# Two folds of VectorE moved from the ends of chunks to the middle of later chunks

**Profile.** One profiled execution on the slowest core, in us unless ns is written; L12 is line 12 of the kernel. 1 busy time (PEld: TensorE's weight loads), 2 busy tenths in 40 slices (PEclk: granted clock), 3 DMA queues, 4 the chain that ended last, 5 costly groups with the idle time before them and its releaser, 6 DMA issues.

```text
span 1193.7 us, 17611 instructions
## 1 busy us (share of the span) xinstructions
PE 1110.4 (93%) x4507; PEld 830.7 (70%) x4507; DVE 946.2 (79%) x2860; ACT 801.2 (67%) x2718; POOL 842.8 (71%) x951
## 2 busy tenths in 40 slices
PE   0059999999999999999999999999999999999998
PEld 0027777777777777777777667777777777777687
DVE  4027888889898989898888668888888888886787
ACT  5016767777777767777777567777677777775674
POOL 6754787788687887788688646887877884453354
PEclk9999999999999999999999999999999999999999
DMA  6256568764876568674876428765676757763342
GB/s 178 37 125 141 110 126 174 153 137 88 178 165 125 117 131 184 135 149 87 183 163 124 98 49 180 164 134 106 130 176 144 147 97 175 168 130 78 66 86 48
DMA packets 73708, 154.70 MB, mean 130 GB/s; under 512 B 14435, under 2 KB 27637, under 8 KB 73606
## 3 DMA queue, kind: packets, MB, share of 16 engines
q0 software_dynamic: 28272, 85.81, 40.6%
q1 hardware_dynamic: 45334, 67.77, 21.4%
HBM read 66.49 MB, written 3.81 MB: 59 GB/s over the span
## 4 chain that ended last, share of the span: by engine, by line
PE 81%; DVE 6%; issue 5%; DMA 2%; ACT 2%; SPq 2%; another core or an unknown queue 1%; DVEq 0%; ACTq 0%
PE bank L682 63%; PE l_acc L666 15%; DVE acc L548 3%; DMA z<-e_rows 2%; ACT prod L421 1%; PE misc L715 1%; PE misc L711 1%; DVE z L508 1%; DVE p2acc L566 0%; DMA e_rows<-e_t 0%; DVE t_sum L556 0%; DVE p L589 0%; DVE t_sum L560 0%; DVE p2l L602 0%
## 5 line engine op out<-in xcount | busy, mean ns | idle before, releaser
L421 ACT ACTIVATE prod<-bank,emb 128x128 f32<-128x128 f32 x2552 | 720.5, 376 | 305.5 <-PE bank L682 272.4
L548 DVE SCALAR_TENSOR_TENSOR acc<-bank,emb,acc 128x128 f32<-128x128 f32 x2184 | 613.3, 340 | 142.7 <-PE bank L682 124.7
L682 PE MATMUL bank<-w2h,x1h 128*128 128x512 f32 (+1 forms) x1280 | 535.4, 418 | 9.4 <-DVE acc L548 6.1
L682 PE MATMUL bank<-w2l,x1h 128*128 128x512 f32 (+1 forms) x1280 | 494.3, 386 | 0.0
L682 PE MATMUL bank<-w2h,x1l 128*128 128x512 f32 (+1 forms) x1280 | 467.0, 427 | 5.5 <-issue 3.8
L310 POOL DMA_INDIRECT emb<-tbl,idx x312 | 310.5, 995 | 82.2 <-issue 76.0
L682 PEld LDWEIGHTS bank<-w2h,x1h 128*128 128x128 f32 x1280 | 240.8, 188 | 107.6 <-issue 56.9
L682 PEld LDWEIGHTS bank<-w2h,x1l 128*128 128x128 f32 x1280 | 240.5, 188 | 89.8 <-issue 35.7
L330 POOL TENSOR_TENSOR tree<-prod 128x640 f32<-128x640 f32 x127 | 240.2, 1892 | 83.2 <-DMA prod<-prod 83.2
L682 PEld LDWEIGHTS bank<-w2l,x1h 128*128 128x128 f32 x1280 | 240.7, 188 | 61.5 <-issue 22.4
L321 POOL DMA_DIRECT2D prod<-prod x127 | 125.1, 985 | 173.7 <-ACT prod L421 171.5
(11 more groups left out here) (96 smaller groups left out, 289.3 us busy)
## 6 DMA issues: line engine op xcount, KB each, us to landing
prod<-prod POOLq DMA_DIRECT2D x127, 640.0 KB
z<-e_rows SPq DMA_DIRECT2D x160, 234.0 KB
z<-e_rows SPq DMA_DIRECT2D x192, 78.0 KB
emb<-tbl,idx POOLq DMA_INDIRECT x312
z<-e_rows SPq DMA_DIRECT2D x32, 156.0 KB
prod<-w_by_h SPq DMA_DIRECT2D x3, 832.0 KB
e_rows<-e_t SPq DMA_DIRECT2D x8, 256.0 KB
wt<-w_top SPq DMA_DIRECT2D x2, 512.0 KB
```

The source lines that it names most:

```text
L421: last = nc.scalar.activation(prod[:, ct % P_RING, i, n * S:(n + 1) * S], bank[:, (ct * NB + k) % RING, n * S:(n + 1) * S], ACT.Copy, scal ...
L548: nc.vector.scalar_tensor_tensor(dst, src, scale, dst if step else b2_row[:, :], ALU.mult, ALU.add).then_inc(v_step, 1)
L682: last = nc.tensor.matmul(out_bank[:, 0:b - a], x, w[:, a:b], start=(n == 0), stop=(n == 2))
```

**Timings so far.**

| | before |
|---|---|
| device time, median of 3 | 1197.61 us (1196.55 to 1199.03) |
| time of the profiled execution | 1195.75 us |
| its span | 1193.7 us |
| TensorE (PE) busy | 1110.4 us, 93% |
| VectorE (DVE) busy | 946.2 us, 79% |
| ScalarE (ACT) busy | 801.2 us, 67% |
| GpSimd (POOL) busy | 842.8 us, 71% |
| granted TensorE clock, mean | 0.997 |

**Computes.**

```python
def _cin_layer(x0, xk, W, b):
    out = jnp.einsum('bhd,bmd,shm->bsd', xk, x0, W) + b[None, :, None]
    return jax.nn.relu(out)
x1 = _cin_layer(x0, x0, W1, b1)        # x0 = e: B x 39 x 16
x2 = _cin_layer(x0, x1, W2, b2)        # W2: 128 x 128 x 39
p1 = x1.sum(axis=-1)                   # B x 128
p2 = x2.sum(axis=-1)                   # B x 128
z = jnp.concatenate([p1, p2], axis=-1)
h = jnp.maximum(jnp.concatenate([z, dense_ctx], axis=1) @ W_top1 + b_top1, 0.0)
h = jnp.maximum(h @ W_top2 + b_top2, 0.0)
y = h @ W_top3
```

**Patch.** With tiles of 4 chunks, p2 of a tile was folded after bank 36 of the chunk just behind the tile (c = 4, 8, ...). It is now folded after bank 23 of the chunk behind that one (c = 5, 9, 13, 21, 25), except for the two tiles that a batch of the tower needs at once (c = 16 and 28), which stay. p1 of a tile was folded after bank 37 of the chunk in which its last layer 1 is made (c = 2, 6, ...). It is now folded after bank 25 of the next chunk (c = 3, 7, ..., 27), except for the last tile, which stays. Nothing else is changed, and both folds are the same instructions as before.

```diff
@@ -58,12 +58,13 @@
 X1_AT = 27
 X1L_AT = 31
 P1_AT = 34
-P1_FOLD_AT = 38
+P1_FOLD_AT = 25
 LIFT_AT = (10, 15)
 LIFT_COPY_AT = (12, 17)
 REP_AT = 26
 MERGE_AT = (22, 27, 29)
 FOLD_AT = 36
+LATE_FOLD_AT = 24
 BATCHES = (range(0, 4), range(4, 7))
 BATCH_IN = (17, 29)
 MLP_AT = (2, 5, 9, 14, 19, 24, 30, 36)
@@ -629,11 +630,15 @@
                         make_x1l(f)
                     if f < CHUNKS and g == P1_AT:
                         sum_p1(f)
-                    if f < CHUNKS and f % CPT == CPT - 1 and g == P1_FOLD_AT:
-                        fold_p1(f // CPT)
+                    if f == CHUNKS - 1 and g == P1_AT + 4:
+                        fold_p1(TILES - 1)
+                    if f < CHUNKS and f and f % CPT == 0 and g == P1_FOLD_AT:
+                        fold_p1(f // CPT - 1)
                     if c >= 1 and g in MERGE_AT:
                         merge(c - 1, MERGE_AT.index(g))
-                    if c >= CPT and c % CPT == 0 and g == FOLD_AT:
+                    if c >= CPT and c % CPT == 0 and c + 1 in BATCH_IN and g == FOLD_AT:
+                        fold_p2(c // CPT - 1)
+                    if c >= CPT and c % CPT == 1 and c not in BATCH_IN and g == LATE_FOLD_AT:
                         fold_p2(c // CPT - 1)
             merge_last()
 
```

**Outcome.** The edit cost 0.78% of the run time.

| | before | after |
|---|---|---|
| median time, 9 runs each | 1196.12 us (1193.29 to 1199.03) | 1206.20 us (1199.80 to 1216.63) |
| time of the profiled execution | 1195.75 us | 1211.64 us |
| its span | 1193.7 us | 1209.8 us |
| PE, DVE, ACT, POOL busy | 1110.4, 946.2, 801.2, 842.8 us | 1118.8, 957.2, 800.2, 845.0 us |

The ratio is 1.0078 (95% interval 1.0049 to 1.0107): the change makes the kernel 0.8% slower, some 10 us. The runs also spread over 17 us where those of before spread over 6, and the profiled one is the second slowest of the nine, so its trace shows more of the effect than the median holds.

A forecast was written before the change was run, and what follows sets the result against it. TensorE, 93% busy, was taken to bound the loop. Nine held merge steps at 1.9 us (17 us) plus about 3 us net loss from lateness made about 20 us: 1217 us, range 1199 to 1228.

The forecast's parts named there:

- TensorE bounds the loop and loses what VectorE is late with: Loop: TensorE, 93% busy, issues layer-2 banks back to back, stopping only when VectorE or ScalarE frees one late.
- A moved p2 fold gains at most 0.4 us at its old place: Old p2 places: a fold of 1.07 us costs TensorE 0.4 us, so moving five gains at most 2 us.
- The p1 folds at the old place, said to cost hardly anything: Chunk's end: TensorE loses hardly anything behind a p1 fold, so moving it away gains hardly anything.
- The new places have no slack, since the first merge step is 3 us long there: New places: first merge add takes 3.00 us, VectorE has no idle until the second, a 1.07 us fold passes almost whole.
- The rival in which waits swallow the folds: New places: VectorE's bank waits absorb folds, 2 us gained, 1195.5 us; no own chance, within 0.2% given 0.10.
- Seven p1 folds lose 0.4 us each: Chunk's end: p1 lateness leaves 0.4 us stalls, p2 folds break even, about 3 us net loss.
- The late third merge step meets GpSimd's add and is held until it is nearly over: Last merge step, about 1 us later, meets GpSimd's 1.96 us add and is held some 1.9 us more.
- About nine of the twelve meet it: Moved folds: about nine of twelve make the last merge step collide with GpSimd's add, 17 us; all twelve gives 1224 us.
- the forecast's term of 17 us: Last merge step: nine collisions with GpSimd's add at 1.9 us each, 17 us; without these collisions 1201 us.

The follow-up runs named there:

- the first four experiments: Both folds moved, third merge step earlier (1.0044); kernel before, third merge step earlier (0.9990); kernel before, only p1 moved, behind bank 25 (1.0057) or at bank 30 (1.0041).

**Why the prediction was right in direction and too high in size.**

The work goes by chunks (4 values of d of 128 examples, 33 us each), for which TensorE fills 40 banks from a ring of five, and VectorE and ScalarE free them. VectorE merges the sums of a chunk in three steps in the middle of the next chunk: the first (L557) adds its own two accumulators, the second (L561) adds GpSimd's sum, and the third (L565 or L567) adds into p2acc. The main cause of the slowdown is that a fold moved ahead of these steps makes the third one late, so that in some chunks it runs into GpSimd's add (L331, 1.97 us), is held until that add is over, and TensorE runs out of free banks. In the profiled execution five chunks were held; they lost 2.7 to 4.0 us each, 16.9 us together, of a span that grew by 16.1. In the seven other chunks the fold cost 0 to 0.6 us, 2.8 us together, and the chunks at the old places gave back 3.3 us.

- **TensorE bounds the loop and loses what VectorE is late with: right.** TensorE's waits for VectorE rose from 6.1 to 17.3 us in the trace.
- **A moved p2 fold gains at most 0.4 us at its old place: a little low.** Chunks 8, 12, 20 and 24 became 0.55 to 0.60 us shorter without it. The p1 folds at the old place, said to cost hardly anything, gave back about 0.2 us each on average (1.3 us for seven with p1 alone moved behind bank 30).
- **The new places have no slack, since the first merge step is 3 us long there: true of some executions of a chunk only.** In the trace before, that step took 2.24 to 3.08 us in all five chunks that get a p2 fold. In the trace after it took 0.68 to 0.73 us in three of them, chunks 9, 13 and 21, and the fold cost 0.02, 0.37 and nothing. In the four p1 chunks that weren't held it took 2.12 to 2.50 us; there 0.64 of the fold's 1.07 us reached the second merge step, and nearly all of that was lost. Moving p2 alone changed nothing that can be measured (ratio 1.0004), while with p1 alone moved the ratio was 1.0057. The rival in which waits swallow the folds thus held for about half of the p2 folds and for none of p1.
- **Seven p1 folds lose 0.4 us each: a little low.** Chunks that weren't held grew by 0.6 us, and by 0.95 us on average with the fold put behind the third merge step, where no step of chunks 1 to 30 was held in the trace and the kernel was still 0.41% slower.
- **The late third merge step meets GpSimd's add and is held until it is nearly over: right, at too low a price.** With 1.9 us for the hold and 0.4 us for the lateness a held chunk was to lose 2.3 us. The steps took 1.98 to 2.60 us longer, and the chunks lost 2.7 to 4.0 us, 3.4 on average. About 0.8 us in each of two of them stem from TensorE's granted clock, which fell to 0.50 for 3.4 us behind stalls of 2.57 and 2.07 us; the forecast had no such term. Putting the third step one VectorE bank later in the kernel before, with nothing else changed, held it in 28 chunks and made the kernel 2.3% slower. Putting it 0.65 us earlier in the changed kernel left one hold in place of five in its trace.
- **About nine of the twelve meet it: the step that failed.** Five did in a profiled execution that is itself 5 us above the median, two of seven with p1 alone moved, two of five with p2 alone moved. The forecast took the margin from two chunks (the step ending at the start of the transfer or up to 0.7 us ahead of the add) and assumed that 1 us of lateness crosses it nearly everywhere. The chunks that were held are those in which the first merge step was long in that execution: in these three traces the nine held chunks with a moved fold had a first step of 2.62 us or more, the fifteen others one of 2.65 us or less. With a shorter one the waits take part of the fold, and the third step lands right at the edge: chunks 3, 11, 19 and 27 had it start between 0.48 and 0.75 us ahead of the add, and passed in 0.68 or 0.69 us. So the forecast's term of 17 us (nine times 1.9) was too large: the whole median loss was 10 us, 1206.2 us and not 1217. That the five held chunks of the profiled execution lost 16.9 us is no confirmation of it, as they were fewer, each dearer, in one of the slowest executions.

How the median's 10 us divide is not shown to the same degree, as the runs without a profile don't tell how many steps were held. From the trace after one can estimate: without a hold seven p1 folds at 0.6 us and five p2 folds at 0.13 us would cost 4.9 us, and the chunks at the old places gave back 3.3 us, which leaves 1.6 us. A hold adds 3.0 us to that on average, so that the median would stand for about three held chunks. Lateness alone is no small thing where the place is worse: with only p1 moved, to behind the third step, the kernel was 5 us slower, with the p2 folds left at their old places. The holds may also bring in the spread, which was 17 us from the fastest to the slowest run of the change, 15 us with p1 alone moved, 7.6 us with p1 behind the third step; the kernel before had 5.7 us in its nine runs, though 13.4 in the 35 beside the first four experiments. The slowest of the nine runs, 1216.63 us, also had the lowest mean granted clock, 0.990 against 0.993 to 0.996 in the others. The changed kernel with the third step earlier kept a spread of 15.7 us with one hold in its trace, so that step's place alone does not settle it.

On what lets the two engines hold each other, the Trainium skill's page "SBUF — State Buffer", section "Who interferes with whom", says that a VectorE instruction with two SBUF inputs contends with a GpSimd instruction that reads SBUF, that one in a two-port mode, which a `tensor_scalar` can enter, contends with GpSimd too, and that a `tensor_reduce` on trn2 never does. The traces before and after agree: the first merge step and the third one of L566 or L567 (both inputs in SBUF, 0.68 us alone) and the third one of L565 (a `tensor_scalar` from SBUF to SBUF, 0.41 us alone) were stretched beside GpSimd's add to as much as 3.57, 3.28 and 2.52 us, while all folds took 1.05 to 1.09 us, also the one of chunk 5 after the change, which ran beside GpSimd's last tree add.

**What to carry to other kernels.**

Before moving a piece of work on an in-order engine to where it seems to have time, list what stands behind it in that stretch and against what its start is timed on other engines: a microsecond of lateness is cheap where waits follow, costs most of itself where none do, and cost 2.7 to 4.0 us here where it pushed an instruction into another engine's that holds it. Read that slack from every instance of the place and from more than one profile, since the first merge step of chunk 9 took 2.79 us in the trace before and 0.68 in the trace after, and take the profile after the change anew. When the same program is held in other chunks in another run, one profile doesn't give the median's loss. Look at the granted clock behind every long stall, as the stall's own length may not be all that is lost.

**What the runs showed of the hardware that was not expected.**

A VectorE instruction was held even when the profile has it start first. In chunk 7 after the change the third step starts 0.12 us ahead of the transfer's instruction and 0.75 us ahead of the add, and is held for 3.28 us; in chunk 19 the same step with 0.13 and 0.75 us passes in 0.68. Timeline after, chunk 7 and chunk 19:

```profile
353.41 3.28 DVE L567 SCALAR_TENSOR_TENSOR p2acc<-t_sum,p2acc 128x512 f32<-128x512 f32 x1
...
353.53 1.02 POOL L322 DMA_DIRECT2D prod<-prod  x1
354.16 1.97 POOL L331 TENSOR_TENSOR tree<-prod 128x640 f32<-128x640 f32 x1
355.67 1.31 POOL L343 TENSOR_TENSOR tree<-tree 128x128 f32<-128x128 f32 x1
...
777.75 0.68 DVE L567 SCALAR_TENSOR_TENSOR p2acc<-t_sum,p2acc 128x512 f32<-128x512 f32 x1
...
777.88 1.01 POOL L322 DMA_DIRECT2D prod<-prod  x1
778.50 2.01 POOL L331 TENSOR_TENSOR tree<-prod 128x640 f32<-128x640 f32 x1
780.03 0.88 POOL L343 TENSOR_TENSOR tree<-tree 128x128 f32<-128x128 f32 x1
```

The same page says that whichever instruction starts first keeps the shared ports for its whole length; by the starts in this profile that would let the step of chunk 7 pass, and it did not. Spans of GpSimd are rough, so which of the two truly began first stays open. The wait also doesn't end with the add: the held step ends 0.56 us after it (L567 in chunk 7) or 0.30 us after it (L565 in chunk 5), and GpSimd's next add (L343) then takes 1.31 us in place of 0.88 in chunk 7, and 1.03 in chunk 5.

TensorE's granted clock was not lowered by every stall of a like length. In the traces with a moved fold it fell to 0.50 for 3.4 us behind four of the six stalls over 2 us from chunk 1 on (2.57 and 2.07 us after the change, 2.56 us with p1 alone moved, 2.17 us with both folds moved and the third step earlier), and stayed at 1.00 behind the two others (2.45 and 2.58 us).
